# V of eight attention heads projected in two groups of four heads with 512 columns, instead of four groups of two with 256

### What is the reference?

```python
def layer(x):                                  # x: (4, 2048, 2048), 16 heads of 128
    h = layernorm(x)
    q, k, v = (split_heads(h @ w.T) for w in (wq, wk, wv))
    scores = einsum('bhqd,bhkd->bhqk', q, k) / sqrt(128)
    attn = softmax(where(causal, scores, min))
    x = x + merge_heads(einsum('bhqk,bhkd->bhqd', attn, v)) @ wo.T
    h = layernorm(x)
    return x + (silu(h @ w_gate.T) * (h @ w_up.T)) @ w_down.T   # hidden 8192
```

### Which lines change?

The V weights of heads 8 to 15 lie in one buffer of 512 columns (four heads), loaded in four pieces of 512 KB for each of two groups, where there were two buffers of 256 columns. A V unit is now 16 matmuls of one key tile and 512 columns instead of 32 of 256. Eight units instead of two run ahead of head 0; heads 0 to 3 and 6 to 13 run two each, and heads 4, 5 and 14 none. The second group's weights are loaded during heads 4 and 5. The numbers of the chunks come from a table. PV of heads 8 to 15 waits for V units by half. Left out below: the declarations, the loop of ScalarE that follows the same order, and the layout of the weights.

```diff
--- before.py
+++ after.py
@@ -59,8 +59,7 @@
     "htm0":   (X0 + 57344, [128, D], BF16),
     "htm1":   (X0 + 61440, [128, D], BF16),
 
-    "wv0":    (X0, [128, NKT, 256], BF16),
-    "wv1":    (X0 + 8192, [128, NKT, 256], BF16),
+    "wvb":    (X0, [128, NKT, 512], BF16),
     "pt":     (X0 + 16384, [128, PT_TOT], BF16),
     "p":      (X0 + 36352, [128, P_TOT], BF16),
     "k0":     (X0 + 54784, [128, S], BF16),
...
@@ -165,41 +164,56 @@
 
 
 
-def it_base(h):
-    return 7 if h == 0 else 10 * h + 5
+
+
+V_FIRST = 8
+V_IN = {}
+for _h in (0, 1, 2, 3, 6, 7, 8, 9, 10, 11, 12, 13):
+    for _i in range(2):
+        V_IN[_h, _i] = V_FIRST + len(V_IN)
+
+
+def chunk_table():
+    order = [("q", 0, 0), ("q", 0, 1)] + [("k", 0, c) for c in range(3)] + [("v", u) for u in range(V_FIRST)]
+    for h in range(NH):
+        order.append(("k", h, 3))
+        if h == NH - 1:
+            order += [("a", 0), ("o", h - 1, 0), ("a", 1), ("a", 2), ("o", h - 1, 1)] + [("a", m) for m in range(3, 7)]
+            continue
+        for i in range(2):
+            if (h, i) in V_IN:
+                order.append(("v", V_IN[h, i]))
+            if h > 0:
+                order.append(("o", h - 1, i))
+            order.append(("q", h + 1, i))
+        order += [("k", h + 1, c) for c in range(3)]
+    order += [("a", m) for m in range(7, 11)] + [("o", 15, 0)]
+    order += [("a", m) for m in range(11, 14)] + [("o", 15, 1), ("a", 14), ("a", 15)]
+    return {name: n for n, name in enumerate(order)}
+
+
+CHUNK = chunk_table()
+N_WORK = [(len(CHUNK) + 1) // 2, len(CHUNK) // 2]
 
 
 def n_k(h, c):
-    if c == 3:
-        return it_base(h)
-    if h == 0:
-        return 2 + c
-    return it_base(h - 1) + (7 if h > 1 else 5) + c
+    return CHUNK["k", h, c]
 
 
 def n_q(h, c):
-    if h == 0:
-        return c
-    return it_base(h - 1) + ((3, 6) if h > 1 else (2, 4))[c]
+    return CHUNK["q", h, c]
 
 
 def n_v(u):
-    h = u // 2 - 1
-    if h < 0:
-        return 5 + u
-    return it_base(h) + ((1, 4) if h > 0 else (1, 3))[u % 2]
+    return CHUNK["v", u]
 
 
 def n_o(h, half):
-    if h == NH - 1:
-        return (169, 173)[half]
-    return it_base(h + 1) + (2, 5)[half]
+    return CHUNK["o", h, half]
 
 
 def n_a(m):
-    if m < 7:
-        return it_base(15) + (1, 3, 4, 6, 7, 8, 9)[m]
-    return (165, 166, 167, 168, 170, 171, 172, 174, 175)[m - 7]
+    return CHUNK["a", m]
 
 
 class Ctx:
...
@@ -415,15 +429,12 @@
     def v_unit(u):
         n = n_v(u)
         b = work_bank(n)
-        pair, m = u // 8, u % 8
-        if m == 0:
-            pe.wait_ge(k.d_wv[pair % 2], 16 * (pair // 2 + 1))
-        for t in range(2):
-            for cc in range(NKT):
-                mm = pe.matmul(bank(k, b, t * 256, (t + 1) * 256),
-                               h1[:, cc, (2 * m + t) * 128:(2 * m + t + 1) * 128],
-                               sb["wv%d" % (pair % 2)][:, cc, :],
-                               start=(cc == 0), stop=(cc == NKT - 1))
+        t = u % 16
+        for cc in range(NKT):
+            if t == 0 and cc % 4 == 0:
+                pe.wait_ge(k.d_wvb[cc // 4], 16 * (u // 16 + 1))
+            mm = pe.matmul(bank(k, b), h1[:, cc, t * 128:(t + 1) * 128], sb["wvb"][:, cc, :],
+                           start=(cc == 0), stop=(cc == NKT - 1))
         mm.then_inc(k.p_w[n % 2], 1)
 
     def scores(h, i):
...
@@ -447,8 +458,9 @@
     def pv_chunk(h, half):
         n = n_o(h, half)
         b = work_bank(n)
-        if h >= 8 and half == 0:
-            for u in (8 * (h // 2 - 4) + 6, 8 * (h // 2 - 4) + 7):
+        if h >= 8:
+            g = 16 * (h // 4 - 2)
+            for u in (g + 10, g + 11) if half == 0 else (g + 14, g + 15):
                 pe.wait_ge(k.c_w[n_v(u) % 2], n_v(u) // 2 + 1)
         col = 0
         for slots in (((5, 4), (3, 2)), ((7, 6), (1,), (0,)))[half]:
...
@@ -483,7 +495,8 @@
         if h == NH - 1:
             wo_a(at)
         elif at in (0, 2):
-            v_unit(2 * h + 2 + at // 2)
+            if (h, at // 2) in V_IN:
+                v_unit(V_IN[h, at // 2])
         elif at in (1, 3):
             q_chunk(h + 1, at // 2)
         else:
...
@@ -494,8 +507,8 @@
     q_chunk(0, 1)
     for c in range(3):
         k_chunk(0, c)
-    v_unit(0)
-    v_unit(1)
+    for u in range(V_FIRST):
+        v_unit(u)
     pe.wait_ge(k.a_va, 16)
     pe.wait_ge(k.v_va, 16)
     for h in range(NH):
...
@@ -927,10 +940,10 @@
 
     def v_copy(u):
         n = n_v(u)
-        pair, m = u // 8, u % 8
+        g, t = u // 16, u % 16
         act.wait_ge(k.p_w[n % 2], n // 2 + 1)
-        out = bass.AP(sb["v"], (8 + 2 * pair) * S + 2 * m * 128, [[NH * S, 128], [128, 2], [S, 2], [1, 128]])
-        act.copy(out, bank(k, 6 + n % 2)).then_inc(k.c_w[n % 2], 1)
+        act.copy(sb["v"][:, 8 + 4 * g:12 + 4 * g, t * 128:(t + 1) * 128],
+                 bank(k, 6 + n % 2)).then_inc(k.c_w[n % 2], 1)
 
     def o_copy(h, half):
         n = n_o(h, half)
...
@@ -1073,6 +1086,10 @@
     def chunk_done(n):
         pool.wait_ge(k.p_w[n % 2], n // 2 + 1)
 
+    def wvb_load(g, cc):
+        pool.dma_start(out=sb["wvb"][:, 4 * cc:4 * cc + 4, :],
+                       in_=k.wvb[g, :, 4 * cc:4 * cc + 4, :]).then_inc(k.d_wvb[cc], 16)
+
     for g in range(2):
         for cc in range(4):
             pool.dma_start(out=sb["wva%d" % g][:, 4 * cc:4 * cc + 4, :],
...
@@ -1080,8 +1097,8 @@
     pool.dma_start(out=sb["wq"][:, :, :], in_=k.wq[0, :, :, :]).then_inc(k.d_wq, 16)
     pool.dma_start(out=sb["wk"][:, :, :], in_=k.wk[0, :, :, :]).then_inc(k.d_wk, 16)
     pool.wait_ge(k.p_va[0], 16)
-    for pair in range(2):
-        pool.dma_start(out=sb["wv%d" % pair][:, :, :], in_=k.wvp[pair, :, :, :]).then_inc(k.d_wv[pair], 16)
+    for cc in range(4):
+        wvb_load(0, cc)
     chunk_done(n_q(0, 1))
     pool.dma_start(out=sb["wq"][:, :, :], in_=k.wq[1, :, :, :]).then_inc(k.d_wq, 16)
     for h in range(NH - 1):
...
@@ -1094,11 +1111,13 @@
         if h + 2 < NH:
             chunk_done(n_q(h + 1, 1))
             pool.dma_start(out=sb["wq"][:, :, :], in_=k.wq[h + 2, :, :, :]).then_inc(k.d_wq, 16)
-        if h in (2, 6):
-            pair = 2 if h == 2 else 3
-            chunk_done(n_v(8 * (pair - 2) + 7))
-            pool.dma_start(out=sb["wv%d" % (pair % 2)][:, :, :],
-                           in_=k.wvp[pair, :, :, :]).then_inc(k.d_wv[pair % 2], 16)
+        if h in (4, 5):
+            if h == 4:
+                chunk_done(n_v(14))
+                chunk_done(n_v(15))
+            wvb_load(1, 2 * (h - 4))
+            pool.wait_ge(k.p_s, 8 * h + 6)
+            wvb_load(1, 2 * (h - 4) + 1)
 
     def xr_load(j):
         if 3 <= j < 11:
```

More of the change, by code:

```diff
@@ L215, in build_nc @@
     k.wva = nc.dram_tensor("wva_t", [2, 4, 128, 4, 512], F32, kind="ExternalInput")
-    k.wvp = nc.dram_tensor("wvp_t", [4, 128, NKT, 256], F32, kind="ExternalInput")
+    k.wvb = nc.dram_tensor("wvb_t", [2, 128, NKT, 512], F32, kind="ExternalInput")
     k.woa = nc.dram_tensor("woa_t", [NH, 128, 1024], F32, kind="ExternalInput")
@@ L249, in build_nc @@
         k.d_wk = sem("d_wk")
-        k.d_wv = sems("d_wv", 2)
+        k.d_wvb = sems("d_wvb", 4)
         k.d_pt = sems("d_pt", NQ)
@@ L549, in pe_program @@
         if pos == 1:
-            pe.wait_ge(k.c_w[0], 88)
-            pe.wait_ge(k.c_w[1], 88)
+            pe.wait_ge(k.c_w[0], N_WORK[0])
+            pe.wait_ge(k.c_w[1], N_WORK[1])
         wo_b(pos)
@@ L950, in act_program @@
     q_copy(0, 1)
-    v_copy(0)
-    v_copy(1)
+    for u in range(V_FIRST):
+        v_copy(u)
     for h in range(NH):
@@ L955, in act_program @@
         exp(h, 0)
-        if more:
-            v_copy(2 * h + 2)
+        if (h, 0) in V_IN:
+            v_copy(V_IN[h, 0])
         if h > 0:
@@ L963, in act_program @@
         exp(h, 2)
-        if more:
-            v_copy(2 * h + 3)
+        if (h, 1) in V_IN:
+            v_copy(V_IN[h, 1])
         if h > 0:
@@ L1187, in _host_prep @@
     wva = wv_in[:, :, 0:1024].reshape(4, 4, 128, 2, 512).transpose(3, 0, 2, 1, 4)
-    wvp = wv_in[:, :, 1024:2048].reshape(NKT, 128, 4, 256).transpose(2, 1, 0, 3)
+    wvb = wv_in[:, :, 1024:2048].reshape(NKT, 128, 2, 512).transpose(2, 1, 0, 3)
     wo_in = wo.T.reshape(NH, 128, D)
@@ L1192, in _host_prep @@
         "wq_t": by_head(wq), "wk_t": by_head(wk),
-        "wva_t": np.ascontiguousarray(wva), "wvp_t": np.ascontiguousarray(wvp),
+        "wva_t": np.ascontiguousarray(wva), "wvb_t": np.ascontiguousarray(wvb),
         "woa_t": np.ascontiguousarray(wo_in[:, :, 0:1024]), "wob_t": np.ascontiguousarray(wo_in[:, :, 1024:2048]),
```

### Where does the old version spend its time?

One profiled execution on the slowest core, in us unless ns is written; L12 is line 12 of the kernel. 1 busy time (PEld: TensorE's weight loads), 2 busy tenths in 40 slices (PEclk: granted clock), 3 DMA queues, 4 the chain that ended last, 5 costly groups with the idle time before them and its releaser, 6 DMA issues.

```text
span 2103.2 us, 27666 instructions; the slowest of 8 cores (2083.7 to 2103.2 us)
## 1 busy us (share of the span) xinstructions
PE 2028.5 (96%) x10293; PEld 1010.5 (48%) x10480; DVE 1084.7 (52%) x1361; ACT 439.2 (21%) x672; POOL 216.9 (10%) x412
## 2 busy tenths in 40 slices
PE   3999999999999988799999999999999999999999
PEld 2545565656565533344444444444444444444444
DVE  4532656565656636667777777777777401010101
ACT  2331343433333310012222222222222000000000
POOL 1000000000000120111111121121121100000000
PEclk9999999999999999899999999999999999999999
DMA  9423777696766797748776666666566767465651
GB/s 228 154 59 61 106 119 107 101 127 103 108 103 106 138 125 162 126 99 151 150 143 92 87 84 90 87 84 94 84 87 90 157 127 154 80 147 90 131 101 60
DMA packets 244963, 236.81 MB, mean 113 GB/s; under 512 B 176608, under 2 KB 176736, under 8 KB 241760
## 3 DMA queue, kind: packets, MB, share of 16 engines
q0 software_dynamic: 58752, 142.63, 44.7%
q1 hardware_dynamic: 186080, 92.40, 20.4%
HBM read 306.28 MB, written 20.97 MB: 156 GB/s over the span
## 4 chain that ended last, share of the span: by engine, by line
PE 93%; DMA 5%; DVE 1%; issue 1%; SPq 0%; POOL 0%; ACT 0%; DVEq 0%; POOLq 0%; ACTq 0%
PE psA L575 20%; PE psW L411 10%; PE psA L613 10%; PE psB L575 10%; PE psW L423 5%; PE psW L401 5%; PE psW L613 5%; PE psB L613 5%; PE psW L575 5%; PE psA L373 3%; PE psW L462 3%; PE psA L444 2%; DMA xt<-xkv 2%; PE psB L373 2%; PE psA L539 1%; PE psW L539 1%
## 5 line engine op out<-in xcount | busy, mean ns | idle before, releaser
L575 PE MATMUL psA<-h,s 128*128 128x512 bf16 x973 | 232.7, 379 | 1.0
L411 PE MATMUL psW<-h,wk 128*128 128x512 bf16 x1007 | 229.1, 379 | 0.9
L575 PE MATMUL psA<-h,a 128*128 128x512 bf16 x971 | 222.8, 379 | 2.2 <-DVE h L871 0.8
L575 PE MATMUL psB<-t,a 128*128 128x512 bf16 x973 | 222.9, 379 | 1.0
L886 DVE TENSOR_TENSOR osb<-psA,x2r 128x512 f32<-128x512 f32 x16 | 11.1, 692 | 396.6 <-PE psA L613 396.6
L613 PE MATMUL psA<-wd,hidden 128*128 128x512 bf16 x753 | 190.7, 379 | 0.8
L411 PEld LDWEIGHTS psW<-h,wk 128*128 128x128 bf16 x1024 | 100.2, 98 | 117.4
L575 PEld LDWEIGHTS psA<-h,a 128*128 128x128 bf16 x992 | 96.9, 98 | 118.6 <-issue 2.1
L946 ACT ACTIVATE p<-psA,stats 128x1280 bf16<-128x1280 f32 (+1 forms) x64 | 105.4, 1648 | 229.3 <-DVE stats L707 229.3
L575 PEld LDWEIGHTS psA<-h,s 128*128 128x128 bf16 x992 | 97.1, 98 | 117.0
L575 PEld LDWEIGHTS psB<-t,a 128*128 128x128 bf16 x992 | 97.1, 98 | 117.0
(11 more groups left out here) (131 smaller groups left out, 2377.5 us busy)
## 6 DMA issues: line engine op xcount, KB each, us to landing
wd<-wd_t POOLq DMA_DIRECT2D x64, 512.0 KB, 5.2
a<-wg_t POOLq DMA_DIRECT2D x124, 256.0 KB, 6.8
a<-wu_t POOLq DMA_DIRECT2D x124, 256.0 KB, 7.3
xt<-xkv SPq DMA_DIRECT2D x16, 1024.0 KB, 6.4
wq<-wq_t POOLq DMA_DIRECT2D x16, 512.0 KB, 7.9
wk<-wk_t POOLq DMA_DIRECT2D x16, 512.0 KB, 7.7
xr<-xkv POOLq DMA_DIRECT2D x16, 512.0 KB, 6.4
x2r<-x2s SPq DMA_DIRECT2D x32, 256.0 KB, 7.1
```

The costliest lines, as they stand in the source:

```text
L411: mm = pe.matmul(bank(k, b), sb["wk"][:, cc, :], h1[:, cc, c * 512:(c + 1) * 512], start=(cc == 0), stop=(cc == NKT - 1))
L575: mm = pe.matmul(bank(k, b), left[:, c, :], right[:, c, :], start=(c == 0), stop=(c == 7))
```

### How fast was the old version?

| what | value |
|---|---|
| three runs | 2103.28, 2148.01 and 2446.27 us |
| profiled execution, its own time | 2104.77 us |
| span in the profile (slowest core, core 2) | 2103.2 us |
| spans of the eight cores | 2083.7 to 2103.2 us |
| TensorE matmul busy | 2028.5 us (96%) |
| VectorE busy | 1084.7 us (52%) |
| ScalarE busy | 439.2 us (21%) |
| chain that ended last | TensorE 93%, DMA 5%, VectorE 1% |

### What happened to the run time?

Run time stayed within half a per cent, up by 0.43%.

| | before | changed |
|---|---|---|
| undisturbed runs | 2099.87 to 2103.28 us (4 of 6) | 2108.06 to 2114.23 us (6 of 6) |
| profiled execution, its own time | 2104.77 us | 2109.26 us |
| TensorE matmul busy, slowest core | 2028.5 us | 2029.3 us |

The change made the kernel slower: 1.0043 times the time before, 95% interval 1.0032 to 1.0055, about 9 us. (In some executions the cores of one die run at a lower clock; the ratio is that of the others, called undisturbed here.)

What follows compares the result with a forecast made beforehand. TensorE was taken to bound the kernel where the change acts, so its time removed plus its new waits were summed: 2103.3 - 1.3 + 4 + 1.3 + 1, about 2108 us. The prediction was 2107 us, range 2092 to 2130.

Steps and rivals of the forecast that it cites:

- The shorter V matmul list saves 1.3 us: V products on TensorE: 1024 matmuls of 256 columns cost 116.9 us, 512 of 512 columns 115.6; 1.3 us removed.
- The copy that PV must wait for costs 1.3 us once: Head 12's second PV half waits for the preceding V unit, whose copy stands behind an exponential; 1.3 us added once.
- The second group's last weights come about 1 us late: Head 5's last 512 KB pieces, with wq ahead, come close to head 6's first V unit; perhaps 1 us late.
- Each of the three thin heads waits 1 to 2 us for transposes, 4 us in all: Heads 4, 5 and 14, without V units, lose cover for transposes of P; 1 to 2 us each, about 4 in all.
- the collision of the transposes with the loads: In the thin heads, named the strongest way to slower by over 2%, giving 2146 us; chance of slower 0.06.
- the last and smallest tile of P: Scaled at 582.64 us; second PV half, without two V units, starts near 586.0; estimated 1 to 2 us waiting per thin head.
- The longest landing, 13.3 us, as a rare case: Transposes land in 2.3 to 13.3 us, median 5.1; the longest landing entered only the case of slower by over 2%.
- A wait costs its length: The sum took TensorE time removed plus new TensorE waits: 4, 1.3 and 1 us added, with no further cost.
- The total: 2103.3 - 1.3 + 4 + 1.3 + 1, about 2108 us; the prediction given was 2107 us.
- The worst case, three waits of 10 us and ten for the weights: Loads and transposes collide in the thin heads, with waits by the longest landing; said to give 2146 us.
- the cover lost per thin head: Heads 4, 5 and 14 lose two V units each ahead of PV, claimed as 7.3 us of cover each.

### Why was the prediction right in part and wrong in the size?

The main cause of the slowdown is that the weights of the second group are loaded just in the heads that have no V units. The loads hold up the transposes of P: on all eight cores the one that PV waits for was issued 1.2 to 7.6 us late in heads 4 and 5, against 0.1 us with the loads left out. PV comes 7 us earlier in such a thin head than in a full one, and TensorE waits. Heads 4 to 6 lost 7.0 us on the mean core; with the loads left out they lost 1.9 us and the kernel took about 2104 us instead of 2111; with the loads kept and heads 4 and 5 filled with other work of the same length they lost 0.7 us.

- *The shorter V matmul list saves 1.3 us.* Right. A head with two V units went from 35.54 to 35.46 us, 0.04 us per unit, 1.3 us for 32.
- *The copy that PV must wait for costs 1.3 us once.* Right: 1.56 us of waiting, 1.7 us in the length of head 13 on all cores. With the wait moved to the key tile that needs the copy, head 13 took 35.46 us, as a full head does.
- *The second group's last weights come about 1 us late.* About right: four of eight cores waited 0.4 to 3.2 us, 0.7 us on the mean core.
- *Each of the three thin heads waits 1 to 2 us for transposes, 4 us in all.* This is the step that failed. It priced the loss of cover alone, with the usual landing times (median 5.1 us); the collision of the transposes with the loads had no term in the sum and was kept for the unlikely end of the range. With the loads left out the thin heads 4 and 5 lost 1.9 us in all and head 14 nothing to speak of; the loads added 5.1. That the waits for transposes came to 4.4 us per core, near the 4 forecast, is luck. They did not lie where they were put: head 14, as thin as the others, lost 0.2 us, head 4 lost 0.8, head 5 alone 4.4 and the full head 6 another 1.8. Nor was the tile the right one. The estimate took the last and smallest tile of P; in the changed kernel 15 of the 19 waits for transposes on the eight cores ended when the largest landed, the one of 2048 keys, which the second half of PV reads first.
- *The longest landing, 13.3 us, as a rare case.* The kernel before shows that it was no rare case. It loads V weights in heads 2 and 6, and on all eight cores the two transposes issued next to that load took 9 to 13 us to land. Core 2, the two transposes beside the load in head 6, then those issued from 438.8 to 527.2 us:

```profile
DMA to landing us min/median/max: 12.0/12.7/13.3
```
```profile
DMA to landing us min/median/max: 2.3/4.0/8.3
```

- *A wait costs its length.* This failed too. The sum had about 5 us of waits for transposes and weights, and heads 4 to 6 waited about 5.0 us; but they lost 7.0, for the matmuls behind some of the waits ran slower. On core 3 a wait of 3.3 us was followed by PV at a granted clock of 0.50, 4.00 us instead of 2.13, and head 5 there lost 6.2 us. That is about 2 us on the mean core which the sum did not have.
- *The total.* The terms added up to 5 us more, the forecast of 2107 us was about 4 more, without a reason for the difference, and about 9 were measured (ratio 1.0043). The heads of the changed kernel explain 7.6 us: 8.9 lost, 1.3 gained. About 2 us stay open. It is not that the slowest core lost more than the others: the mean core's span grew by 9.6 us (2101.6 us in six runs, 2092.0 in five of the kernel before, recorded with the experiments), and the slowest core's by as much (2109.7 and 2100.1). The two profiled executions differ by only 4.5 us: that of the kernel before, with 2104.77 us, was longer than each of its runs that the ratio counts, and that of the changed kernel, with 2109.26 us, shorter than most; why, no run shows.
- *Two sums.* The worst case, three waits of 10 us and ten for the weights, adds up to about 2143 us and not 2146. And the cover lost per thin head was 6.9 us, the difference in a head's length, and not 7.3, since the work behind a V unit starts 3.50 us after it in the kernel before, and not 3.66.

### What carries over to other kernels?

Work that looks like mere filler on a saturated engine is also the time in which transfers land; before it is taken out of a stage, look up the landing times under the load that the change will put there, not the usual ones. The kernel before already had such a place: its heads that load V weights. Don't bring weights into the stage that was just made thin: here the same loads cost 0.7 us under full heads and 7.0 us, with the thinness, under thin ones. And price a wait of TensorE at its length plus what the clock takes afterwards.

### What did the runs show of the hardware?

A wait of 2 to 3 us in an otherwise full stream of matmuls can halve TensorE's clock for several us: on core 3 the granted clock fell from 1.00 to 0.50 (2.4 to 1.2 GHz) at the end of an idle stretch of 3.3 us, and was back at 1.00 by 398 us, matmuls having run since 391.4. It doesn't always. In head 5 of the changed kernel the clock fell on five cores after waits of 2.0 to 3.3 us and stayed at 1.00 on three, among them core 1 with a wait of 3.31 us and core 5 with one of 3.00 and PV at 2.13 us; with the loads left out the longest wait in these heads was 2.2 us and the clock fell on no core. The Trainium skill, "TensorE: Matmul & The Clock Gate", section "HAM oscillation — how this bites in real kernels", tells of a loop that waits for DMA in every step: the wait can throttle the array, so that the next work starts cold. The windows of core 3 agree, for a single wait; those of core 5 show that the outcome varies.

Loads with a cast, issued by GpSimd, slowed DMA transposes issued by SyncE although neither program waited for the other: on core 5 the slowest transpose of one head's length landed after 11.7 us with the loads and after 7.5 us without them. They also slowed the issue: SyncE spent 8.2 us on the issue of one transpose, 1.8 us without the loads, and the next transposes started late although their data were ready.
